# Node stage and gather stage of a graph network: longer distances and three sum banks, degrees by VectorE, the dst table made in the gather stage

## What was changed

In the node stage the update has three banks (`ps_y`), the turned maxima one (`ps_t`), and deviation, scaling, normalised x, turned x and tables stand at longer distances; the table product there makes the src half alone. The dst half is made at the head of the gather stage: TensorE multiplies four blocks into a bank of `ps_h`, VectorE adds the bias, 13 rounds, before the pipelines of these two engines start. The counts are no longer products of the one-hot with ones: VectorE sums the turned one-hots (`dstT`) over their 512 columns in four segments.

```diff
@@ -1526,8 +1526,8 @@
                 shift = sb(t, "shift_x", [P, NB])
                 eps_c = sb(t, "eps_c", [P, 1])
                 arow = sb(t, "arow", [P, NB, D])
-                ps_t = [ps(t, f"ps_t{k}", [P, 512]) for k in range(2)]
-                ps_y = [ps(t, f"ps_y{k}", [P, 512]) for k in range(2)]
+                ps_t = ps(t, "ps_t", [P, 512])
+                ps_y = [ps(t, f"ps_y{k}", [P, 512]) for k in range(3)]
                 ps_x = [ps(t, f"ps_x{k}", [P, 512]) for k in range(2)]
                 ps_ab = [ps(t, f"ps_ab{k}", [P, 512]) for k in range(2)]
                 agg_in = [sem(t, f"agg_in{k}") for k in range(4)]
@@ -1546,7 +1546,6 @@
                 x1T_ready = sem(t, "x1T_ready")
                 ab_ready = sem(t, "ab_ready")
                 a_ready = sem(t, "a_ready")
-                b_ready = sem(t, "b_ready")
                 combined = sem(t, "combined")
                 halved = sem(t, "halved")
                 a_out = sem(t, "a_out")
@@ -1583,29 +1582,29 @@
 
                         def normed(b):
                             act.wait_ge(shift_ready, b + 1)
-                            s.activation(x1[:, b, :], ps_y[b % 2][:, 0:D], ACT.Identity, bias=shift[:, b:b + 1],
+                            s.activation(x1[:, b, :], ps_y[b % 3][:, 0:D], ACT.Identity, bias=shift[:, b:b + 1],
                                          scale=rstd[:, b:b + 1]).then_inc(x1_ready, 1)
 
                         def aggregate(b):
                             act.wait_ge(agg_turned, b + 1)
                             wait(act, y_ready, b - 1)
-                            s.copy(aggT[0:F, b % 2, :], ps_t[b % 2][0:F, 0:P]).then_inc(aggT_ready, 1)
+                            s.copy(aggT[0:F, b % 2, :], ps_t[0:F, 0:P]).then_inc(aggT_ready, 1)
 
                         def tables(b):
-                            act.wait_ge(b_ready, b + 1)
+                            act.wait_ge(ab_ready, b + 1)
                             s.copy(arow[:, b, :], ps_ab[b % 2][:, 0:D]).then_inc(a_ready, 1)
 
                         def deviation(b):
                             act.wait_ge(var_ready, b + 1)
                             s.activation(std[:, b:b + 1], mv[:, b, 1:2], ACT.Sqrt, bias=eps_c[:]).then_inc(std_ready, 1)
                         act.wait_ge(ones_set, 2)
-                        for t in range(NB + 4):
-                            for lag, stage in ((0, aggregate), (2, normed), (4, tables), (1, deviation)):
+                        for t in range(NB + 5):
+                            for lag, stage in ((0, aggregate), (2, deviation), (3, normed), (5, tables)):
                                 if 0 <= t - lag < NB:
                                     stage(t - lag)
                         act.wait_ge(combined, 1)
-                        s.copy(w2n_s[:], ps_t[0][:, 0:D])
-                        s.copy(b2n_s[:], ps_t[1][:, 0:D])
+                        s.copy(w2n_s[:], ps_t[:, 0:D])
+                        s.copy(b2n_s[:], ps_y[0][:, 0:D])
 
                     @block.tensor
                     def _(pe):
@@ -1613,12 +1612,12 @@
 
                         def turn(b):
                             pe.wait_ge(agg_in[b % 4], 16 * (b // 4 + 1))
-                            wait(pe, aggT_ready, b - 1)
-                            m.transpose(ps_t[b % 2][0:F, 0:P], agg_all[:, b, :], ident[:]).then_inc(agg_turned, 1)
+                            wait(pe, aggT_ready, b)
+                            m.transpose(ps_t[0:F, 0:P], agg_all[:, b, :], ident[:]).then_inc(agg_turned, 1)
 
                         def update(b):
-                            to = ps_y[b % 2][:, 0:D]
-                            wait(pe, x1_ready, b - 1)
+                            to = ps_y[b % 3][:, 0:D]
+                            wait(pe, x1_ready, b - 2)
                             m.matmul(to, x1T[:, P * b:P * b + P], wo1_s[:], start=True, stop=False)
                             pe.wait_ge(aggT_ready, b + 1)
                             m.matmul(to, aggT[:, b % 2, :], wo2_s[:], start=False, stop=True).then_inc(y_ready, 1)
@@ -1631,17 +1630,18 @@
                         def tables(b):
                             pe.wait_ge(x1T_ready, b + 1)
                             wait(pe, a_ready, b - 1)
-                            m.matmul(ps_ab[b % 2][:, 0:2 * D], x1T[:, P * b:P * b + P], ew1_s[:], start=True, stop=True).then_inc(ab_ready, 1)
+                            m.matmul(ps_ab[b % 2][:, 0:D], x1T[:, P * b:P * b + P], ew1_s[:, 0:D], start=True, stop=True).then_inc(ab_ready, 1)
                         pe.wait_ge(wo1_set, 1)
                         pe.wait_ge(ones_set, 2)
-                        for t in range(NB + 3):
-                            for lag, stage in ((0, turn), (1, update), (3, tables), (2, turn_x1)):
+                        for t in range(NB + 5):
+                            for lag, stage in ((0, turn), (1, update), (5, tables), (4, turn_x1)):
                                 if 0 <= t - lag < NB:
                                     stage(t - lag)
                         pe.wait_ge(last_w_in, 16 * 7)
                         pe.wait_ge(aggT_ready, NB)
-                        m.matmul(ps_t[0][:, 0:D], ew2_s[:], nw1b_s[:], start=True, stop=True)
-                        m.matmul(ps_t[1][:, 0:D], eb2_s[:].broadcast_to([D, P]), nw1b_s[:], start=True, stop=True).then_inc(combined, 1)
+                        pe.wait_ge(x1_ready, NB)
+                        m.matmul(ps_t[:, 0:D], ew2_s[:], nw1b_s[:], start=True, stop=True)
+                        m.matmul(ps_y[0][:, 0:D], eb2_s[:].broadcast_to([D, P]), nw1b_s[:], start=True, stop=True).then_inc(combined, 1)
 
                     @block.vector
                     def _(dve):
@@ -1655,13 +1655,9 @@
                             dve.wait_ge(x1_turned, b + 1)
                             v.tensor_copy(x1T[:, P * b:P * b + P], ps_x[b % 2][:, 0:P]).then_inc(x1T_ready, 1)
 
-                        def dst_table(b):
-                            dve.wait_ge(ab_ready, b + 1)
-                            v.tensor_tensor(bpart[:, D * b:D * b + D], ps_ab[b % 2][:, D:2 * D], eb1_s[:], ALU.add).then_inc(b_ready, 1)
-
                         def variance(b):
                             dve.wait_ge(y_ready, b + 1)
-                            v.bn_stats(stats[:, b, :], ps_y[b % 2][:, 0:D]).then_inc(stats_ready, 1)
+                            v.bn_stats(stats[:, b, :], ps_y[b % 3][:, 0:D]).then_inc(stats_ready, 1)
                             dve.wait_ge(stats_ready, b + 1)
                             v.bn_aggr(mv[:, b, :], stats[:, b, :]).then_inc(var_ready, 1)
 
@@ -1672,7 +1668,7 @@
                             v.scalar_tensor_tensor(out=shift[:, b:b + 1], in0=mv[:, b, 0:1], scalar=-1.0, in1=rstd[:, b:b + 1],
                                                    op0=ALU.mult, op1=ALU.mult).then_inc(shift_ready, 1)
                         for t in range(NB + 4):
-                            for lag, stage in ((3, turned), (2, scaling), (4, dst_table), (1, variance)):
+                            for lag, stage in ((3, scaling), (4, turned), (1, variance)):
                                 if 0 <= t - lag < NB:
                                     stage(t - lag)
 
@@ -1681,14 +1677,15 @@
                 idx = sb(t, "idx", [P, 4, 4], I32)
                 a_rows = sb(t, "a_rows", [P, 4 * RING, D])
                 ohd = sb(t, "ohd_f", [P, 4, 4, P])
+                BQ = -(-NB // 4)
                 key = sb(t, "key_b", [P, 4, 4, KEY])
                 dloc = sb(t, "dloc_c", [P, 4, 4])
                 dstT = sb(t, "dstT_b", [P, 2, 4, P])
+                edges = sb(t, "edges_of", [P, 4, 4])
                 h = sb(t, "h", [P, 4, 4, D])
                 ps_t = [ps(t, f"ps_tt{k}", [P, 512]) for k in range(2)]
                 ps_h = [ps(t, f"ps_h{k}", [P, 4, D]) for k in range(2)]
                 ps_s = [ps(t, f"ps_s{k}", [D, 4, P]) for k in range(2)]
-                ps_n = [ps(t, f"ps_n{k}", [P, 512]) for k in range(2)]
                 idx_in = [sem(t, f"idx_in{k}") for k in range(4)]
                 landed = sem(t, "landed")
                 key_in = [sem(t, f"key_in{k}") for k in range(4)]
@@ -1703,6 +1700,9 @@
                 h_ready = sem(t, "h_ready")
                 sum_ready = sem(t, "sum_ready_b")
                 add_chain = sem(t, "add_chain")
+                b_made = sem(t, "b_made")
+                b_taken = sem(t, "b_taken")
+                edges_ready = sem(t, "edges_ready")
                 with nc.Block() as block:
                     @block.gpsimd
                     def _(pool):
@@ -1740,13 +1740,14 @@
                             k = u % 2
                             adds.turn(i)
                             dve.wait_ge(sum_ready, i + 1)
+                            dve.wait_ge(edges_ready, i + 1)
                             to = offsets(nc, mybir.EngineType.DVE, dd_row[0:1, bass.ds(4 * i, 4)], NP - P)
```

(24 more changed lines are left out.)

## The program it belongs to

```python
# N = 6250 nodes, E = 100000 edges sorted by dst, D = 128, F = 96
# layer 0: edge messages, maximum per src node, update
msg = relu((x @ W_m1.T + b_m1)[src] + (x @ W_m2.T + b_m2)[dst] + edge_attr @ W_me.T + b_me)
msg = relu(msg @ W_net.T + b_net)
agg = segment_max(msg, src, N)
x1 = layernorm(x + x @ W_o1.T + b_o1 + agg @ W_o2.T + b_o2)
# layer 1
message = gelu(concat(x1[src], x1[dst]) @ eW1 + eb1) @ eW2 + eb2
aggregated = segment_sum(message, dst, N)
out = layernorm(x1 + x1 + gelu(concat(x1, aggregated) @ nW1 + nb1) @ nW2 + nb2)
```

## The kernel as it stood

| | |
|---|---|
| time, median of 3 | 2852.22 us (2851.33 to 2857.69) |
| profiled execution | 2850.75 us, its span 2849.1 us |
| busy, whole span | TensorE 2465.8, VectorE 1922.8, ScalarE 1006.4, GpSimd 1857.9 us |
| node stage: first gather to last work | about 1703 to 1788 us |
| busy of 1740 to 1750 us (node) | TensorE 9.59, VectorE 7.53, ScalarE 8.12, GpSimd 7.61 us |
| busy of 1760 to 1770 us (node, GpSimd adds a bias) | TensorE 7.88, VectorE 8.33, ScalarE 5.54, GpSimd 9.28 us |
| busy of 2000 to 2400 us (gather) | TensorE 352.02, VectorE 206.33, ScalarE 90.17, GpSimd 302.81 us |
| busy of 2770 to 2780 us (end of gather) | TensorE 10.00, VectorE 4.43, ScalarE 2.15, GpSimd 1.29 us |
| granted clock of TensorE | 0.975 mean; 1.00 in 2000 to 2400 us; 0.52 in 1790 to 1800 us |

### Its profile

How to read it: one execution, slowest core, us unless ns; L and a number is a source line. 1 busy time by engine, 2 the same in 40 slices (tenths; PEclk the granted TensorE clock), 3 DMA queues, 4 the chain that set the end, 5 groups by cost and what they waited for, 6 DMA issues and landing times. The chain is left out here.

```text
span 2849.1 us, 92390 instructions
## 1 busy us (share of the span) xinstructions
PE 2465.8 (87%) x23996; PEld 2171.2 (76%) x23997; DVE 1922.8 (67%) x9459; ACT 1006.4 (35%) x2286; POOL 1857.9 (65%) x2595
## 2 busy tenths in 40 slices
PE   7778888888888888799999989788888888998997
PEld 6568777777777777477777766688888888898997
DVE  8678777777777777677778777444455555555556
ACT  7334333333333333144444447222222222222225
POOL 1047777777777777654444447677777777777764
PEclk9789999999999999899999999999999999999999
DMA  5021111111111111188889972222222222222221
GB/s 186 29 56 47 45 45 46 45 45 46 45 45 45 46 45 50 46 220 226 227 224 228 226 182 70 54 54 54 54 54 54 53 54 54 54 54 54 54 50 46
DMA packets 582005, 236.12 MB, mean 83 GB/s; under 512 B 512257, under 2 KB 553773, under 8 KB 581677
## 3 DMA queue, kind: packets, MB, share of 16 engines
q1 hardware_dynamic: 298020, 98.53, 15.3%
q0 software_dynamic: 52736, 93.92, 11.8%
q10 hardware_dynamic: 231176, 42.79, 7.4%
HBM read 142.39 MB, written 98.65 MB: 85 GB/s over the span
## 5 line engine op out<-in xcount | busy, mean ns | idle before, releaser
L1041 POOL DMA_INDIRECT edge_in_src_order<-u,place x784 | 754.7, 963 | 261.9 <-issue 185.1
L1714 POOL DMA_INDIRECT a_rows<-src_table,idx x782 | 742.7, 950 | 255.4 <-issue 237.1
L1411 POOL COPY m_s<-m 128x144 f32 x832 | 233.0, 323 | 245.3 <-PE ps_pre L1458 244.7
L1814 ACT ACTIVATE h<-ps_h 128x512 f32<-128x512 f32 x208 | 124.2, 597 | 758.4 <-PE ps_h L1786 660.4
L1759 DVE TENSOR_SCALAR ohd_f<-iota_b,dloc_c 128x128 f32<-128x128 bf16 x832 | 185.9, 291 | 260.8 <-PE ps_n L1796 256.8
L1795 PE MATMUL ps_s<-ohd_f,h 128*128 128x128 f32 x1664 | 359.4, 306 | 0.0
L1747 DVE TENSOR_TENSOR hsumT<-hsumT,ps_s 128x128 f32 x832 | 239.4, 288 | 156.6 <-issue 67.9
L1781 PE MATMUL ps_h<-a_rows,ident 128*128 x1664 | 240.3, 288 | 114.4 <-SPq L1723 98.1
L1434 DVE TENSOR_TENSOR_SCAN top<-same,top,ps_net 96x512 f32<-96x512 bf16 x207 | 264.1, 1276 | 97.9 <-PE ps_net L1465 97.6
L1258 PE MATMUL ps_u<-we_s,attrT 128*128 128x384 f32 x392 | 173.9, 525 | 158.6 <-ACT u L1335 158.6
L1335 ACT COPY u<-ps_u 128x384 f32<-128x384 f32 x196 | 93.7, 478 | 603.0 <-DMA edge_in_src_order<-u,place 586.2
(11 more groups left out here) (356 smaller groups left out, 5472.0 us busy)
## 6 DMA issues: line engine op xcount, KB each, us to landing
u_in<-edge_in_src_order SPq DMA_DIRECT2D x208, 192.0 KB, 3.3
running_max<-row ACTq DMA_DIRECT2D x208, 192.0 KB, 4.1
rowt<-src_row SPq DMA_DIRECT2D x208, 130.0 KB, 3.7
key_b<-edge_keys ACTq DMA_DIRECT2D x832, 1.5 KB
edge_in_src_order<-u,place POOLq DMA_INDIRECT x784, 2.2
a_rows<-src_table,idx POOLq DMA_INDIRECT x782
edge_attributes<-in_edge_attr SPq DMA_DIRECT2D x8, 784.0 KB, 12.3
attr_in<-edge_attributes SPq DMA_DIRECT2D x196, 32.0 KB, 1.9
```

The lines of the kernel that those rows point to most:

```text
L1041: pool.indirect_dma_start(u_d, bass.IndirectOffsetOnAxis(place[:, u, j:j + 1], 0), ur[:, u, j, :], None).then_inc(sent[u], 16)
L1411: last = nc.gpsimd.tensor_copy(m1_s[:, u, j, :], m1[:].bitcast(F32)[:, bass.ds(at[j], 3 * F // 2)])
L1714: pool.indirect_dma_start(a_rows[:, 4 * u + j, :], None, a_d, bass.IndirectOffsetOnAxis(idx[:, u % 4, j:j + 1], 0)).then_inc(got[u % 4], 16)
```

## Timing with the edit

The edit hardly moved the run time (-0.48%).

The changed kernel takes 2839.15 us (median of 4, 2837.99 to 2840.92); the kernel before took 2853.22 us on the same chip. The ratio is 0.9952, with a 95% interval of 0.994 to 0.9965: 10 to 17 us less, about 14. The profiled executions have spans of 2849.1 and 2838.6 us, 10.5 us apart.

A forecast was written before the change was run, and what follows sets the result against it. The prediction took the two-bank update loop to bound the node stage and GpSimd's gathers the gather stage; -9 us and -2 us summed to -11 us, giving 2841 us, 8 times in 10 between 2833 and 2847.

The forecast's parts named there:

- the loop it named: Node stage: update output in two banks, so an update waits for normalised x of two blocks before, behind five small steps.
- The two banks of the update hold a block to 1.47 us: Node stage: with output in two banks, each update waits for normalised x two blocks before, so blocks take 1.47 us.
- Opening the loop, and taking the dst half off TensorE and VectorE: Node stage: third bank and longer distances open the loop; halving the table product takes 0.28 us per block off VectorE.
- The stage falls to GpSimd's 1.25 us, less 10.5, plus 1 for filling: Node stage: 49 blocks fall from 1.47 to 1.25 us, 10.5 us less, minus 1 us of filling: about 9 us.
- GpSimd bounds the gather stage; removed products are worth nothing per group: Gather stage: 784 gathers of 1.25 us without wait; removing 234 us of count products only widens TensorE's idle time.
- The forecast of 3.3 to 3.9 us of VectorE per group: Gather stage: a 0.6 us reduction raises VectorE's group from about 3.3 to 3.9 us, under the group's 4.7 us.
- The dst table hides behind the first gathers: Gather stage start: 13 rounds hold TensorE and VectorE some 15 us while gathers fill eight places; TensorE catches up later.
- The last groups lose 2 us: End of gather stage: only groups after the last gather run at TensorE's pace; their time falls by about 2 us.
- A falling clock could make it slower: Gather stage: TensorE idles a third; if its clock halves, products take 6.4 us per group, total near 3100 us; slower: 0.05.

## Afterwards

### Why the prediction held in its sum, and where it was wrong

**The main cause.** The kernel became about 14 us faster, some 7 us of it in the node stage and 3 in the last groups of the gather stage by the traces. In the node stage a block took 1.47 us because of a circle within one turn: turn of x1 on TensorE, its copy on VectorE, and only behind that copy, in VectorE's program order, the reciprocal and the shift of the next block, then that block's normalised x on ScalarE, which the next turn of x1 waits for. With longer distances and the scaling ahead of the copy a block takes 1.29 us. It pays only together with the move of the product with the dst half of the weights out of this stage: both together, with nothing else changed, gave 7.2 us (2843.59 against 2850.8), while distances and banks alone gave nothing (2851.37 against 2851.12) and the dst half alone at most 5 us, with the block still at 1.47 us. In the last groups the gain comes from the count products that TensorE no longer makes: with nothing but these replaced, the time from the last gather to the final stage fell from 17.0 to 14.1 us.

The forecast of 2841 us came near partly by luck: the loop it named was not the one that bound, the node stage gave 7.0 us where 9 were forecast, and the last groups 3.3 where 2 were.

**"The two banks of the update hold a block to 1.47 us": wrong.** The 1.47 us were read rightly, the loop behind them was not. With three banks and the old distances the block still took 1.47 us and the node stage 89.6 us (90.1 before). The start times of the kernel before would have told: six rows from 1750.79 to 1752.26 us that follow each other with no slack, none of them an update, while the root on the way through the banks had ended 0.18 us before the reciprocal that reads it started. Where TensorE waited would not have told: it stood 26.1 us, in 48 waits, ahead of the turn of x1, but that turn comes ahead of the next update in its program and needs the same normalised x.

**"Opening the loop, and taking the dst half off TensorE and VectorE": wrong in kind.** The prediction listed the dst half as work taken off. Its 0.28 us of VectorE were worth nothing as work: taken away alone they left 1.47 us. What counted was its place in a second circle, in which ScalarE's copy of the src half waits for VectorE's addition of the dst half (9.8 us in 43 us of the stage, in the kernel with distances and banks alone). That circle takes 1.50 us. It came with the new distances; in the kernel before, whose blocks took 1.47 us, no circle of 1.50 us can have stood.

**"The stage falls to GpSimd's 1.25 us, less 10.5, plus 1 for filling": mis-sized, and the bound named was not the one reached.** (0.22 us times 49 is 10.8, and 10.5 less 1 is 9.5; the forecast said about 9.) The normalised x on ScalarE, before and then changed, splits the 7.0 us:

```profile
L1586 ACT ACTIVATE x<-ps_y,shift_x,rstd x49: 457/457/458, 1708.3 to 1783.7; 128x128 f32<-128x128 f32 x49
```

```profile
L1585 ACT ACTIVATE x<-ps_y,shift_x,rstd x49: 457/457/458, 1709.3 to 1775.7; 128x128 f32<-128x128 f32 x49
```

From the first to the last normalised x 75.4 us became 66.4: the pace gave 9.0. From the first gather of maxima (1700.8 and 1700.9) to the first normalised x 7.5 us became 8.4, and from the last normalised x to the first table gather (1790.9 and 1784.0) 7.2 became 8.3: filling and draining cost 2.0 us, where 1 was forecast. The pace stayed above 1.25 us though GpSimd's gathers did not hold it (1.26 us each): a block took 1.29 us, by a circle of 2.58 us over two turns that runs through the program orders of all three engines, as the start times of the changed kernel show; no run tested it. The longer draining has two causes that are not told apart: the extra turns of the pipeline, and a granted clock of 0.50 from 1770 to 1785 us, where the kernel before had 1.00.

GpSimd's five additions of a bias at the end of the stage cost about 4.1 us in both kernels: five blocks took 11.47 us before and 10.57 after, in place of 7.35 and 6.45 at the pace of the others. They are no part of the missing gain, though leaving them out would be worth more than was missing: the changed kernel without them had a node stage of 77.5 us in place of 83.1.

The Trainium skill, on the page GPSIMD Engine Reference, section Specifications, lists the SBUF interfaces as shared with VectorE, with contention for instructions in a 2-port performance mode or with two SBUF inputs. The trace agrees: the shift, which reads two tensors in SBUF, grew from 0.16 to as much as 1.42 us during the additions, and the copy of the turned x1, which reads PSUM, stayed at 277 to 293 ns in all 49. Four blocks there took 2.04 us each, which is the distance from the start of one addition to the next.

**"GpSimd bounds the gather stage; removed products are worth nothing per group": right.** The gathers took 979.7 us before and 979.4 after, and TensorE's wait for them grew from 98 to 185 us. The reduction that sums the one-hots on VectorE took 0.68 us where 0.6 was estimated and held up nothing. The forecast of 3.3 to 3.9 us of VectorE per group was read too high: from 1900 to 2700 us VectorE was busy 417 us before and 511 after, 2.5 and 3.0 us for each group of 4.7. The Trainium skill, page VectorE: DVE Perf Modes, section The perf-mode tier table, caps `tensor_reduce` at the single rate in every format; at the 0.96 GHz of its Specifications that is an estimate of 533 ns for 512 columns, and the trace's 677 ns show no faster mode.

**"The dst table hides behind the first gathers": right for the changed kernel.** Its 13 rounds, the last begun at 1796.2 us, started at 1781.4 us while the gathers went on from 1784.0 us at their 1.25 us, and in the changed kernel the gathers' total did not grow. In the two kernels with the moved dst half and counts as products it was 982.8 and 982.1 us, against 979.7 and 980.8 with the dst half in its old place; both were read from the slowest execution of their kernel, so a cost of some 2 us there is neither shown nor excluded.

**"The last groups lose 2 us": mis-sized.** The time from the last gather to the final stage fell by 3.3 us, and by 2.9 us in the kernel before with nothing but the new counts. That kernel was 5.4 us faster than before (4 to 9 by the interval), so this part of the change may be worth more than its last groups. Where the rest lies was not settled: its profiled execution was the slowest of nine, at 2852.39 us where the median is 2845.70. Nor do the times say that more was gained than forecast, for the 11 us lie inside the measured 10 to 17; the two traces differ by 10.5.

**"A falling clock could make it slower": did not come.** From 1900 to 2700 us TensorE was busy 590 us in place of 710, so it idled a quarter of the time and not a third, and its granted clock was 0.99 in place of 1.00.

### What to carry to other kernels

When every turn of a software pipeline takes the same time and no engine is full, follow the start times from one instance of a step to its next; the steps that follow without slack are the loop, and a dependence that exists only through one engine's program order counts as much as one of data. Before expecting a gain from opening it, look for the loops that the new order makes: here one of 1.50 us per block took the place of one of 1.47, and each of the two edits alone gave nothing clear of noise. With both, a third one of 1.29 us per block was left, above the 1.26 us of the gathers. Work taken from an engine that waits for another one pays only where the other has finished.

### What the runs showed of the hardware

A VectorE step of one column per partition with two inputs in SBUF took up to 1.42 us (2.01 us in the kernel before) while GpSimd added 128x896 tensors from SBUF, and 0.16 us otherwise. The additions started 2.04 us apart, and the long steps ended within 0.1 us after a new one had started (1767.22 and 1767.16 us).

The 784 table gathers took 979.7, 980.8, 982.8 and 982.1 us in the four traces with counts as products, and 979.4, 979.4, 975.6 and 976.9 us in the four with the reduction: 3.5 us apart in the mean, with one execution each and the nearest two 0.3 us apart. It would account for the 2 us of the new counts that the last groups do not hold, but no run tells it from chance. What differs is the gather itself and no wait between gathers: from 1800 to 2700 us one took 949, 951, 953 and 953 ns in the mean in the first four, and 949, 949, 944 and 946 ns in the others, and 4 ns are 3 us in 784 gathers. The two longest totals come from executions that were the slowest of their kernels.

From trace to trace the node stage began between 1697.0 and 1703.4 us after the same work, and the final stage took 61.5 to 64.3 us. Stage lengths within a trace told these kernels apart where spans could not.
